# Router work between scores, and shared-expert up products of a third batch ahead of the expert blocks

### What does this kernel compute?

```python
def _expert(x, w1, b1, w3, b3, w2, b2):
    h = silu((x @ w1 + b1) * (x @ w3 + b3))
    return h @ w2 + b2

x = x + attention(layernorm(x), ctx, ctx, Wq, bq, Wo, bo)       # 16 heads, softmax
xf = layernorm(x).reshape(-1, 256)
scores = softmax(xf @ gate_w.T)
_, idx = top_k(scores + gate_b, 2)                              # two experts per token
w = take_along_axis(scores, idx, axis=-1)
rw = zeros((T, 8)).at[arange(T)[:, None], idx].add(w)
y = sum over experts e of rw[:, e] * _expert(xf, w1[e], ..., b2[e])
z = _expert(xf, sw1, sb1, sw3, sb3, sw2, sb2)                   # the shared expert
out = x + y + z
```

### What does the change do?

The router's transposes, products and counts move from behind the weighted sum of a key tile into the tile, between its third and fourth score; the counts of the first two batches are asked for one key tile earlier. Behind attention the order of the work on TensorE, VectorE and ScalarE is new: the up product of chunk 2 and the down product of batch 0 are cut in parts around the router of the last batch, and an exponential of one column on a spare tile stands ahead of the last router exponentials. The three up products of batch 2 stand ahead of the blocks, the last of them between the transpositions of the first two blocks, with a bank of its own; batch 2's down product stays in the tail. The first up product of batch 3 takes the place of batch 2's in the last block. The diff, without the declaration of the spare tile:

```diff
@@ -52,7 +52,7 @@
     ctx_v = ctx_in.rearrange("b (j p) d -> b p j d", p=P)
     out_v = out.rearrange("b (j p) d -> b p j d", p=P)
     ROUTE = [(0, 2 * TB), (2 * TB, 3 * TB), (3 * TB, NT)]
-    AHEAD_SH = B - 2
+    AHEAD_SH, AHEAD_UP = B - 2, B - 1
     q_dram = nc.dram_tensor("q_parts", (B, 3 * NG, DK, GH * S), BF16).ap()
@@ -357,7 +358,9 @@
         def sh_bank(n):
-            return 2 * (n % 2) if n < FC * AHEAD_SH else 3 - 2 * (n % 2)
+            if n < FC * AHEAD_UP - 1:
+                return 2 * (n % 2)
+            return 6 if n == FC * AHEAD_UP - 1 else 1 + 2 * (n % 2)
         def ring_base(b):
             return PRE + PER + (PER + TB) * (b - 1) if not isinstance(b, int) or b else PRE
@@ -824,12 +827,16 @@
             sh_silu(0, 0)
             x2T_evac(B - 1, 4)
             sh_silu(0, 1)
+            sh_first(0, 2)
+            act.activation(lex_spare[:, :], ident[:, 0:1], ACT.Exp)
             exp_logits(2)
-            sh_first(0, 2)
             sh_silu(0, 2)
             for ch in range(FC):
                 sh_first(1, ch)
                 sh_silu(1, ch)
+            sh_first(2, 0)
+            sh_silu(2, 0)
+            sh_first(2, 1)
             def x_evac(n, par):
                 act.wait_ge(s_xbp, n + 3)
@@ -850,7 +857,10 @@
                 act.activation(e_hT[0:FL, par, FC - 1, :], ps[0:FL, 5, (FC - 1) * P:FC * P], ACT.Copy).then_inc(s_hT, 1)
             x_evac(0, 0)
+            sh_silu(2, 1)
+            sh_first(2, 2)
             x_evac(1, 1)
+            sh_silu(2, 2)
             h_make(0, 0)
             def blocks(n, par, r):
@@ -867,10 +877,12 @@
                 if n + 1 < MAX_BLOCKS:
                     h_make(n + 1, 1 - n % 2)
             act.wait_ge(s_z, MAX_BLOCKS)
-            for b in range(AHEAD_SH, B):
-                for ch in range(FC):
-                    sh_first(b, ch)
-                    sh_silu(b, ch)
+            for ch in range(2):
+                sh_first(3, ch)
+            sh_silu(3, 0)
+            sh_silu(3, 1)
+            sh_first(3, 2)
+            sh_silu(3, 2)
         @block.vector
         def _(dve):
@@ -1262,6 +1274,7 @@
             outputs_scale(i, NG - 1)
             outputs_back(i, NG - 1)
             choose(1)
+            sh_product(0, 0)
             for half in range(2):
                 tile = NT - TB + 2 * half
                 dve.wait_ge(s_lastp, half + 1)
@@ -1275,30 +1288,32 @@
             norm_var(last + 2 * TB)
             norm_rstd(last + 2 * TB, 2 + B)
             norm_apply(last + N_LN, 0, NT - TB)
-            sh_product(0, 0)
+            sh_product(0, 1)
             weights(1)
             take_counts(1, 7)
             slots(1)
-            sh_product(0, 1)
             logits(B - 1, B, 4)
             dve.wait_ge(s_gl, 3)
             shift_logits(2)
+            sh_product(0, 2)
             choose(2)
-            sh_product(0, 2)
             weights(2)
             take_counts(2, 5)
             slots(2)
             sh_product(1, 0)
             for half in range(2):
                 sh_add(0, half)
-            block_table()
             sh_product(1, 1)
             sh_product(1, 2)
+            block_table()
+            sh_product(2, 0)
             for half in range(2):
                 sh_add(1, half)
+            sh_product(2, 1)
+            sh_product(2, 2)
             dve.wait_ge(s_up1, FC * SB)
             link(dve.memset(e_hT[96:128, :, FC - 1, :], 1.0))
-            dve.wait_ge(s_h1, FC * AHEAD_SH)
+            dve.wait_ge(s_h1, FC * AHEAD_UP)
             A3 = c[0]
@@ -1363,19 +1378,16 @@
                 dve.tensor_tensor(xres[:, js, :], xres[:, js, :], gath[:, 1, js, :], ALU.add).then_inc(s_fin, 1)
             dve.wait_ge(s_h, 2 + MAX_BLOCKS)
-            sh_product(2, 0)
-            sh_product(2, 1)
+            sh_product(3, 0)
+            sh_product(3, 1)
             results_sum(0)
-            sh_product(2, 2)
-            results_sum(1)
-            sh_product(3, 0)
-            results_sum(2)
-            dve.wait_ge(s_fin, 3)
             for half in range(2):
                 sh_add(2, half)
+            results_sum(1)
+            sh_product(3, 2)
+            dve.wait_ge(s_y1, 1 + 2 * 3)
+            results_sum(2)
             results_sum(3)
-            sh_product(3, 1)
-            sh_product(3, 2)
             dve.wait_ge(s_fin, 4)
             for half in range(2):
                 sh_add(3, half)
@@ -1541,7 +1553,7 @@
                          (2, 3): [(router_product, 1, 2)],
                          (3, 0): [(router_transpose, 2, 0)],
                          (3, 1): [(router_product, 2, 3)],
-                         (3, 3): [(counts, 0, 2)]}
+                         (3, 2): [(counts, 0, 2)]}
             def steps(b):
                 offs, total = batch_units(b)
@@ -1568,6 +1580,16 @@
                             if t == 1 and j == 0 and with_m:
                                 maxima(rb + k, bank_of(b, k), i + 1)
                                 k += 1
+                            if with_wo and not with_s1 and j == 2:
+
+                                if (g, t) == (2, 0):
+                                    pe.wait_ge(s_rc, RING + RING_END - 1)
+                                if (g, t) == (3, 1):
+                                    pe.wait_ge(s_rc, RING + RING_END)
+                                if (g, t) == (3, 2):
+                                    pe.wait_ge(s_gl, 1)
+                                for route, of_part, bank in ROUTER_AT.get((g, t), []):
+                                    route(of_part, bank)
                         if g == 1 and with_wo:
                             pe.wait_ge(s_norm, NG // 2 * b)
                             out_projection(rb + k, bank_of(b, k), t)
@@ -1576,16 +1598,6 @@
                             weighted_sum(i, g, t - 1)
                         elif not (isinstance(i, int) and i == 0):
                             weighted_sum(i - 1, (g - 1) % NG, TB - 1)
-                        if with_wo and not with_s1:
-
-                            if (g, t) == (2, 0):
-                                pe.wait_ge(s_rc, RING + RING_END - 1)
-                            if (g, t) == (3, 1):
-                                pe.wait_ge(s_rc, RING + RING_END)
-                            if (g, t) == (3, 3):
-                                pe.wait_ge(s_gl, 1)
-                            for route, of_part, bank in ROUTER_AT.get((g, t), []):
-                                route(of_part, bank)
             pe.wait_ge(s_wo, 16 * H)
             for b in range(B - 1):
@@ -1640,25 +1652,30 @@
             pe.wait_ge(s_gl, 2)
             pe.wait_ge(s_cntc, 1)
             sh_up(0, 1)
+            sh_up_half(0, 2, 0)
             pe.wait_ge(s_lastx, 2)
             router_transpose(B - 1, 4)
-            sh_up_half(0, 2, 0)
+            sh_up_half(0, 2, 1)
             router_product(B - 1, 4)
-            sh_up_half(0, 2, 1)
-            sh_up_half(1, 0, 0)
+            sh_up(1, 0)
+            pe.wait_ge(s_cntc, 2)
+            pe.wait_ge(s_h1, FC)
+            sh_down_part(0, 0, 0, FC)
+            sh_down_part(0, 1, 0, FC)
             counts(2, 5)
-            sh_up_half(1, 0, 1)
-            pe.wait_ge(s_cntc, 2)
-            sh_down(0)
+            sh_down_part(0, 2, 0, FC)
+            sh_down_part(0, 3, 0, FC)
             sh_up(1, 1)
             sh_up(1, 2)
+            sh_up(2, 0)
             sh_down(1)
+            sh_up(2, 1)
             pe.wait_ge(s_ew, 16 * (3 * E + 4))
             pe.wait_ge(s_blk, 1)
             pe.wait_ge(s_gl, 3)
             pe.wait_ge(s_cntc, 3)
-            pe.wait_ge(s_z1, FC * AHEAD_SH - 1)
+            pe.wait_ge(s_z1, FC * AHEAD_UP - 2)
             def expert_of(n):
                 return pe.value_load(blk[0:1, bass.ds(n, 1)], min_val=0, max_val=E - 1)
@@ -1705,7 +1722,7 @@
                     up(n + 1, 1 - par, 0, ex_next)
                 if isinstance(n, int) and n + 1 == MAX_BLOCKS:
                     pe.wait_ge(s_upc, 2 + MAX_BLOCKS - 1)
-                    sh_up(AHEAD_SH, 0)
+                    sh_up(AHEAD_UP, 0)
                 h_transpose(n, par)
                 if not isinstance(n, int) or n + 2 < MAX_BLOCKS:
                     x_transpose(n + 2, par, r + 1)
@@ -1714,24 +1731,23 @@
                 down(n, par, expert_of(n))
             x_transpose(0, 0, 0)
+            pe.wait_ge(s_y1, 1 + 2 * AHEAD_SH)
+            sh_up(2, 2)
             x_transpose(1, 1, 0)
             ex_first = expert_of(0)
-            pe.wait_ge(s_z1, FC * AHEAD_SH)
+            pe.wait_ge(s_z1, FC * AHEAD_UP - 1)
             up(0, 0, 0, ex_first)
             up(0, 0, 1, ex_first)
-            pe.wait_ge(s_y1, 1 + 2 * AHEAD_SH)
+            pe.wait_ge(s_z1, FC * AHEAD_UP)
             NP = (MAX_BLOCKS - 2) // 2 * 2
             pairs(pe, NP, step)
             for n in range(NP, MAX_BLOCKS):
                 step(n, n % 2, n // 2)
             pe.wait_ge(s_upc, 2 + MAX_BLOCKS)
```

(6 more changed lines are left out.)

### What does the profiler show before the change?

One profiled execution on the slowest core, in us unless ns is written; L12 is line 12 of the kernel. 1 busy time (PEld: TensorE's weight loads), 2 busy tenths in 40 slices (PEclk: granted clock), 3 DMA queues, 4 the chain that ended last, 5 costly groups with the idle time before them and its releaser, 6 DMA issues.

```text
span 540.6 us, 8899 instructions
## 1 busy us (share of the span) xinstructions
PE 498.8 (92%) x2299; PEld 263.3 (49%) x2300; DVE 383.5 (71%) x981; ACT 242.3 (45%) x505; POOL 133.9 (25%) x154
## 2 busy tenths in 40 slices
PE   3999699999999999999998796999999999999987
PEld 2445223223322342234434465677777777777454
DVE  5865599999899979997758763556655566555282
ACT  2576447677566656665551411222333223232211
POOL 5276142430000000110005772122222222222100
PEclk9999779999999999999989988999999999999999
DMA  8789733877566756630009994121222211221291
GB/s 263 179 232 213 247 119 89 236 218 215 167 187 191 200 164 197 186 124 2 2 1 294 386 345 169 45 71 59 59 59 62 75 59 59 59 63 56 73 357 55
DMA packets 61437, 78.83 MB, mean 146 GB/s; under 512 B 8473, under 2 KB 54530, under 8 KB 61410
## 3 DMA queue, kind: packets, MB, share of 16 engines
q1 hardware_dynamic: 58002, 69.13, 43.9%
q0 software_dynamic: 3408, 9.38, 4.5%
HBM read 41.56 MB, written 36.80 MB: 145 GB/s over the span
## 4 chain that ended last, share of the span: by engine, by line
PE 75%; DVE 12%; issue 4%; ACT 3%; DMA 2%; POOL 1%; DVEq 0%; SPq 0%; ACTq 0%
PE ps L1679 17%; PE ps L1476 10%; PE ps L1696 9%; PE ps L1562 9%; PE ps L1452 8%; PE ps L1605 4%; PE ps L1618 4%; DVE nmax L974 3%; PE ps L1688 2%; PE ps L1416 2%; PE ps L1465 2%; PE ps L1425 2%; DMA k_parts<-arena 2%; PE ps L1670 2%; ACT arena L788 1%
## 5 line engine op out<-in xcount | busy, mean ns | idle before, releaser
L974 DVE TENSOR_REDUCE nmax<-ps 128x1 f32<-128x512 f32 x256 | 161.6, 672 | 17.0 <-PE ps L1452 16.3
L788 ACT ACTIVATE arena<-ps 128x512 f32<-128x512 f32 x256 | 134.2, 601 | 77.6 <-PE ps L1562 77.1
L1679 PE MATMUL ps<-arena,work 128*128 x312 | 105.4, 461 | 0.7 <-ACT work L837 0.7
L1452 PE MATMUL ps<-arena 112*128 112x512 bf16 x256 | 98.5, 395 | 2.8 <-DVE nmax L974 2.7
L1562 PE MATMUL ps<-arena 114*128 114x512 bf16 x256 | 97.0, 389 | 2.3 <-ACT arena L788 2.2
L701 POOL DMA_INDIRECT results<-work,token x39 | 37.5, 962 | 143.0 <-DVE work L1335 143.0
L1476 PE MATMUL ps<-arena 128*32 128x512 f32 x512 | 69.1, 611 | 1.0 <-ACT arena L788 1.0
L1679 PEld LDWEIGHTS ps<-arena,work 128*128 128x128 f32 x312 | 54.7, 190 | 21.8 <-issue 3.3
L1562 PEld LDWEIGHTS ps<-arena 114*128 114x128 bf16 x256 | 24.8, 99 | 75.7 <-ACT arena L788 40.9
L1696 PE MATMUL ps<-arena,work 128*128 (+1 forms) x234 | 57.1, 379 | 0.7 <-ACT work L850 0.7
L843 ACT ACTIVATE work<-work 128x352 f32<-128x352 f32 x39 | 19.4, 497 | 74.0 <-DVE work L1318 74.0
(11 more groups left out here) (159 smaller groups left out, 547.3 us busy)
## 6 DMA issues: line engine op xcount, KB each, us to landing
slot_rows<-arena SPq DMA_DIRECT2D x16, 780.0 KB, 5.1
arena<-q_parts SPq DMA_DIRECT2D x32, 192.0 KB, 4.1
arena<-k_parts SPq DMA_DIRECT2D x32, 192.0 KB, 4.2
arena<-in_L_ffn_w SPq DMA_DIRECT2D x16, 352.0 KB
slot_rows<-arena SPq DMA_DIRECT2D x8, 650.0 KB, 4.7
work<-slot_rows SPq DMA_DIRECT2D x39, 130.0 KB, 2.2
arena<-results SPq DMA_DIRECT2D x8, 512.0 KB, 6.9
arena<-in_L_ffn_b SPq DMA_DIRECT2D x2, 1408.0 KB
```

The lines of the kernel that those rows point to most:

```text
L788: act.activation(probs[:, GH * ((TB * i + t) % PROB_TILES) + j, :], ps[:, s2_bank(i, n), :], ACT.Exp, scale=SCALE).then_inc(s_exp, 1)
L974: dve.tensor_reduce(nmax[:, par, u:u + 1], ps[:, BR + bank, :], AX_X, ALU.max, negate=True).then_inc(s_rc, 1)
L1452: pe.matmul(ps[:, BR + bank, :], q_st[0:SR, slot_, j, P * c:P * c + P], k_st[0:SR, slot_, j, :], start=True, stop=True).then_inc(s_rp, 1)
L1679: ins = pe.matmul(ps[:, 1 + 2 * par + half, 0:F], xbT[:, par, k, :], w13_sb[:, ex, k, F * half:F * half + F], start=(k == 0), stop=(k == K ...
```

### How long did it take before?

| What | Value |
|---|---|
| median time of 3 runs | 540.84 us |
| the profiled execution: time, span | 542.38 us, 540.6 us |
| TensorE matmuls busy | 498.8 us (92%) |
| VectorE, ScalarE, GpSimd busy | 383.5, 242.3, 133.9 us |
| mean granted TensorE clock | 0.977 |
| 310 to 320 us: matmuls busy, granted clock, DMA share | 10.00 us, 0.83, 1.07 |
| 320 to 330 us: the same | 7.15 us, 0.89, 0.99 |
| 330 to 335 us: the same | 5.00 us, 0.88, 0.20 |
| rows of the first blocks asked for (L535) | 331.97 us |
| first up product of the blocks (L1679) | 336.82 us |

### What did the forecast say?

TensorE was taken to bound both places, with DMA close behind at the block start. From 540.8 us, 2 for an earlier first block and 9 for the tail were subtracted: about 530 us, range 526 to 535.

### Faster or slower?

Change in run time: -1.3%.

The changed kernel took 533.41 us (median of 4 runs) beside 540.5 us for the kernel before: a ratio of 0.9871, 95% interval 0.985 to 0.9891. The forecast was 530 us, range 526 to 535.

What follows compares the result with a forecast made beforehand.

Steps and rivals of the forecast that it cites:

- the shorter tail: After the last block: 24 matmuls become 8, the 2.01 us wait goes; 12 us, counted as 9 for gather and sums.
- the start of the blocks: Ahead of the first block: batch 2's products cost 10.3 us against gains of 3, 1, some 6 and 2; about 2 us earlier.
- Router work between scores: In attention's key tiles: router work placed between scores covers some of TensorE's 0.3 us waits, gaining about 1 us.
- Earlier counts: Behind attention: counts asked one key tile earlier finish slots(0) some 3.5 us earlier and release the output projection about 3 us earlier.
- filled waits and a fuller clock: TensorE behind attention: waits of 0.98, 3.02 and 2.85 us filled, products of 7.07 us nearer 5.43; some 6 us gained.
- halves placed better: Ahead of the first block: better placed halves gain 2 us against the added products of batch 2.
- The path of the earlier counts: Behind attention: earlier slots let VectorE's last output pass come sooner, releasing the output projection about 3 us earlier.
- The limit of the transfers: Around the block start: DMA is full until about 330 us, so the first block's rows could not come much sooner.
- the tail's 24 matmuls: In the tail: batch 2's three up products, 10.46 us with the first of batch 3, were read as all 24 matmuls.
- The path by which it was to end slower: Block start moves by the full 10.3 us, added products meeting no idle time; tail saves only 8: about 543 us, chance 0.05.

### Why was the prediction right in its direction and range, and short of its number?

**The main cause of the gain is the shorter tail, and the forecast had it.** The three up products of batch 2 left the tail, where TensorE alone set the time. From the last block's result to the end the kernel before took 33.8 us, the changed kernel 24.0. With these products put back into the tail and all else of the change kept, the kernel took 541.88 us (ratio 1.0015, 0.9989 to 1.0041); with these products early and nothing else changed, 536.62 us (0.9934, 0.9906 to 0.9961). The forecast counted 9 us for the tail instead of 12, because the gathered results and four sums of VectorE would take over as the limit. It was 9.8, and the chain that ended last now runs through the gather (8.06 us) and those sums. The kernel took 533.41 us where 530 was forecast, since the blocks did not start earlier and took 1.6 us longer themselves.

**The step that failed is the start of the blocks, forecast about 2 us earlier.** Measured from the last weighted sum ahead of the router, the first block starts 2.3 us later in the first execution profiled (86.8 us instead of 84.5) and no earlier in a second one (84.6). The sum had 12 us of room for 10.3 us of added products; the traces show 8.0 and 10.2. Term by term, where "behind attention" counts from the first shared up product:

- *Router work between scores, 1 us gained.* It lost 1.2 and 1.1 us: the last two quarters took 32.7 and 32.6 us instead of 31.5. Six of the seven 0.3 us waits for ScalarE did go. But VectorE's copies of the transposed rows are now asked for too soon, at waits of 0.65 and 1.60 us that the forecast put at nothing, so the waits of the stretch grew from 2.2 to 2.6 us; and the granted clock from 250 to 283 us was 0.90 instead of 0.95. The old placement varies with that clock: it took 29.9, 31.5 and 32.3 us in three traces, at 1.00, 0.95 and 0.90. The new one took 32.6 to 32.7 us in four traces at 0.90 and 34.2 us in one at 0.84, and none of its traces has a higher clock; whether the placement is the reason stays open.
- *Earlier counts, 3 us; filled waits and a fuller clock, 6; halves placed better, 2.* These 11 us of room behind attention were 9.2 in the first execution: TensorE's waits fell from 10.5 to 3.8 us, and its busy time grew by 7.8 us (42.5 to 50.3) though 10.3 us of products were added. In the second execution, where the product behind the wait for the rows took 3.60 us instead of 5.29, they were 11.4 (the first block 51.9 us behind attention, 53.0 before).
- *The path of the earlier counts.* The forecast had them gain by an earlier output projection. That was wrong: the slots were ready 2.7 us earlier, counted from the last weighted sum ahead of the router, but TensorE had waited only 0.98 us for the output pass behind them, and the output projection came 1.1 us earlier behind attention. What the earlier counts do move is the scatter and with it the token rows of the first block: with the router put back alone they were asked for 47.8 us behind attention and TensorE could use them at 50.3, in the changed kernel they were asked for at 44.8 and 44.0 and used at 48.5 and 48.0. So the term brought about 2 of its 3 us by another path than the one it was worked out for; that it came near is luck. That kernel took 535.62 us, a ratio of 0.9893 (0.9839 to 0.9946), and the gain is not settled better than that.
- *The limit of the transfers.* The forecast named it and gave it no price. With the early products taken out, TensorE waited 4.04 us for the first block's rows and began the blocks 49.6 us behind attention; the kernel before needed 53.0. So about 3.4 us was to be won there with the transfers as they are, and the last product of batch 2 (3.6 us), which stands behind the rows, uses up most or all of that. Moving that product ahead of the rows gave 533.25 us beside 532.87 us for the changed kernel in the same runs: TensorE then waited 1.07 us for the last expert weights. The Trainium skill (DMA: Bandwidth & Descriptors, "Issuing engines are not separate DMA queues") says that transfers issued by different engines share the same 16 DMA engines. The trace agrees, with SyncE's weights and GpSimd's scatter together at a share of 1.04 to 1.09 from 300 to 325 us.

The forecast's reading of the tail's 24 matmuls was off as well: they hold two up products of batch 2 and the first of batch 3, as batch 2's first stood in the last block. The sum does not change by it, since batch 3's first takes that place.

**One cost was not in the sum.** The blocks took 1.6 us longer (169.99 us before, one trace; 171.58 after), and 171.55 to 171.7 us in every kernel with the early products. In the changed kernel VectorE's product of the last chunk comes at 337.72, behind the first up products' start, and its first addition for the blocks starts 3.9 us after that start (337.02 to 340.92) where it was 1.6 us before (336.82 to 338.43). VectorE's timeline before:

```profile
338.43 0.53 DVE L1312 TENSOR_TENSOR work<-ps,arena 128x352 f32<-128x352 f32 x1 [1.36 <-PE ps L1679]
```

And after:

```profile
337.72 0.75 DVE L1156 SCALAR_TENSOR_TENSOR work<-ps,sb_sb,work 96x512 f32<-96x512 f32 x1 [7.39 <-ACT work L811]
...
340.92 0.52 DVE L1327 TENSOR_TENSOR work<-ps,arena 128x352 f32<-128x352 f32 x1 [0.72 <-issue]
```

The same 3.9 us stand in every trace with that product between the transpositions of the first two blocks. With the product ahead of the first block's rows, and with the early products taken out, the blocks took as long (171.7 and 171.8 us), there behind first up products of 5.50 and 5.58 us instead of 3.81.

**The path by which it was to end slower** asked for added products that meet no idle time. Even with the old order and the old router placement they moved the first block by only 4.3 us of their 10.3, so it never came near.

**What the other two parts did.** Together, but without the early products, they gave nothing (541.88 us). Beside the early products they made room: the first block starts 57.3 us behind attention with the early products alone, in a trace with some microseconds at a lower clock, 54.2 with the new order added, 54.5 with the router's placement added, and 54.1 and 51.9 in two executions with both. Against the kernel before, the early products alone have a ratio of 0.9934 and the full change 0.9871 (0.985 to 0.9891) and, in a second set of runs, 0.982 (0.9773 to 0.9868), so the two parts together add some 3 to 6 us; how much each part has of that stays open. The traces show less of it, 0.5 and 2.7 us from the router's start to the end (282.85 us with the early products alone, 282.38 and 280.16 with all), as the router's stretch of the first ran at full clock.

### What carries over to other kernels?

Work of a stage where one engine alone sets the end can be moved to a stage where that engine waits, and pays by the difference of the two; price the receiving stage by its waits and by the other limit under them, here the DMA. Ask for the second limit first: an experiment that leaves the engine idle there (here the early products taken out) shows about how early the next stage could start at all. A step that another engine has to answer, as a copy between a transposition and its product, can be moved forward only as far as that engine is ready.

### What did the runs show of the hardware that was not expected?

The granted clock made equal products differ between executions of one program. Behind the 2.60 us wait for the rows, eight products of the shared expert took 5.29 us at a granted clock of 0.74 (330 to 335 us); in another execution of the same kernel, behind 2.06 us, they took 3.60 us at 1.00. With the early products taken out, two longer waits (2.22 and 4.04 us) stood ahead of the blocks, and the granted clock from 330 to 335 us was 0.50, the lower of the two levels, 1.2 GHz; so a wait of TensorE can cost more than itself, though the wait of 2.06 us did not. The Trainium skill (TensorE: Matmul & The Clock Gate, "What's actually happening") names two states of the clock, 1.2 and 2.4 GHz. The weighted sums agree roughly, 1.94 us against 1.06.

The spare exponential ahead of the router's last one does not save a table load of ScalarE; it moves it. The load of 1.28 us stood between the logits and their exponential before (304.09 to 305.38), and after it ran while the logits were still being made (300.08 to 301.38), so that the exponential followed them directly (301.74).
